# Layer 2's products get memory for a whole chunk, and TensorE runs each layer of a chunk in longer runs

**Trace summary.** How to read it: one execution, slowest core, us unless ns; L and a number is a source line. 1 busy time by engine, 2 the same in 40 slices (tenths; PEclk the granted TensorE clock), 3 DMA queues, 4 the chain that set the end, 5 groups by cost and what they waited for, 6 DMA issues and landing times.

```text
span 523.0 us, 6693 instructions
## 1 busy us (share of the span) xinstructions
PE 492.0 (94%) x2454; PEld 308.2 (59%) x2454; DVE 441.8 (84%) x328; ACT 307.9 (59%) x398; POOL 336.3 (64%) x145
## 2 busy tenths in 40 slices
PE   6797399999999999999999999999999999999998
PEld 2343156666666666666666666666666666666564
DVE  2393599998989898998979899898979899897885
ACT  1322538567494857659394766849385675938230
POOL 0012058869869696978969686986968697793310
PEclk9799699999999999999999999999999999999999
DMA  8999747380837547191825629093653819130000
GB/s 203 242 252 233 220 136 218 111 241 15 235 102 199 154 134 219 46 251 57 248 105 162 190 84 269 2 244 109 191 162 124 228 35 253 65 122 0 1 1 0
DMA packets 24668, 76.67 MB, mean 147 GB/s; under 512 B 4347, under 2 KB 6332, under 8 KB 22588
## 3 DMA queue, kind: packets, MB, share of 16 engines
q1 hardware_dynamic: 23108, 75.38, 51.8%
q10 hardware_dynamic: 1528, 0.87, 0.8%
HBM read 76.23 MB, written 0.00 MB: 146 GB/s over the span
## 4 chain that ended last, share of the span: by engine, by line
PE 55%; ACT 25%; issue 9%; DMA 5%; SPq 3%; DVE 3%; POOL 0%; DVEq 0%; ACTq 0%
PE acc L578 16%; ACT prev L455 10%; PE acc L629 9%; PE acc L607 9%; PE acc L609 8%; PE acc L608 8%; ACT z_hi L437 8%; PE acc L605 5%; ACT prev L448 3%; DMA w_sb<-w 3%; DMA fields<-xf 2%; DVE z L302 2%; ACT direct L462 2%; ACT prev L449 2%; SPq L224 1%
## 5 line engine op out<-in xcount | busy, mean ns | idle before, releaser
L302 DVE TENSOR_TENSOR z<-prev,fields 128x1024 f32<-128x1024 f32 (+2 forms) x224 | 364.4, 1674 | 61.8 <-PE acc L629 32.1
L420 POOL TENSOR_TENSOR z_lo<-z,z_hi 128x1024 fp32r<-128x1024 f32 x140 | 330.4, 2393 | 126.3 <-ACT z_hi L437 126.3
L437 ACT CAST z_hi<-z 128x1024 fp32r<-128x1024 f32 x140 | 146.1, 1044 | 129.1 <-DVE z L302 106.9
L629 PE MATMUL acc<-z,w_sb 128*64 128x256 f32 x1280 | 145.1, 382 | 0.3 <-DVE z L302 0.3
L607 PE MATMUL acc<-z_hi,w_hi 128*128 128x512 f32 x280 | 130.4, 466 | 9.6 <-ACT prev L455 9.4
L629 PEld LDWEIGHTS acc<-z,w_sb 128*64 128x64 f32 x1280 | 89.1, 137 | 54.7 <-issue 12.0
L578 PE MATMUL acc<-z,w_sb 120*128 120x512 f32 x224 | 106.7, 607 | 4.5 <-DVE z L293 4.5
L609 PE MATMUL acc<-z_hi,w_lo 128*128 128x512 f32 x280 | 110.4, 394 | 0.0
L608 PE MATMUL acc<-z_lo,w_hi 128*128 128x512 f32 x280 | 110.2, 394 | 0.0
L455 ACT ACTIVATE prev<-acc,bias_sb 32x512 f32<-32x512 f32 x128 | 82.5, 644 | 2.2
L607 PEld LDWEIGHTS acc<-z_hi,w_hi 128*128 128x128 f32 x280 | 52.7, 188 | 41.6 <-issue 15.7
(11 more groups left out here) (33 smaller groups left out, 49.8 us busy)
## 6 DMA issues: line engine op xcount, KB each, us to landing
shifted<-xs SPq DMA_DIRECT2D x48, 384.0 KB
fields<-xf SPq DMA_DIRECT2D x32, 512.0 KB, 5.1
fields<-xf SPq DMA_DIRECT2D x16, 1024.0 KB, 6.2
fields<-xf SPq DMA_DIRECT2D x32, 256.0 KB, 6.6
shifted<-xs SPq DMA_DIRECT2D x48, 96.0 KB
own<-xs SPq DMA_DIRECT2D x16, 192.0 KB
shifted<-xs SPq DMA_DIRECT2D x16, 192.0 KB
own<-xs SPq DMA_DIRECT2D x16, 48.0 KB
```

What stands on the lines that cost most here:

```text
L302: return nc.vector.tensor_tensor(z.rearrange("p (t n) -> p t n", n=CHUNK), prev[:, None, :].to_broadcast([128, b - a, CHUNK]), slot[:, at ...
L420: nc.gpsimd.tensor_tensor(z1_lo[:, slot, :], z1[:, slot, :], z1_hi[:, slot, :].bitcast(fp32), ALU.subtract).then_inc(z1_lo_made, 1)
L437: nc.scalar.copy(z1_hi[:, n % RING1, :], z1[:, n % RING1, :]).then_inc(z1_hi_made, 1)
L629: last = nc.tensor.matmul(acc[H * h:H * (h + 1), :], w2_sb[:, j * H:(j + 1) * H], z[:, at:at + HALF], start=g == 0 and t == a, stop=g == P ...
```

**Old kernel.**

| | before |
|---|---|
| time, median of 3 | 526.21 us (524.18 to 527.08) |
| profiled execution's own time / its span | 524.82 us / 523.0 us |
| PE busy | 492.0 us (94%) |
| DVE busy | 441.8 us (84%) |
| POOL busy | 336.3 us (64%) |
| ACT busy | 307.9 us (59%) |
| chain that ended last | PE 55%, ACT 25%, issue 9%, DMA 5% |
| DVE waiting for layer 2's matmuls (L629) | 32.1 us in 14 waits |
| PE waiting for `prev1` (L455) | 9.4 us in 13 waits |
| granted PE clock, mean | 0.984 |

**Reference program.**

```python
prev = x
direct = []
for w, b in ((w0, b0), (w1, b1), (w2, b2)):
    h = prev.shape[1]                    # 40, then 64, 64
    wr = w.reshape(128, h, 40)
    out = jnp.einsum('bhd,bmd,ohm->bod', prev, x, wr) + b[None, :, None]
    out = jax.nn.relu(out)
    prev = out[:, :64]
    direct.append(out[:, 64:])
return jnp.concatenate(direct, axis=1).sum(-1) @ wl.T
```

**Change tried.**

`z2` holds the 20 tiles of a chunk instead of three pieces of six, and the ring of the second part of the x fields shrinks from 3 to 2. On TensorE a turn is now: layer 2 of chunk c - 1 (all four pieces), five steps of layer 1 of chunk c + 1, layer 0 of chunk c + 2, the other five steps of layer 1. VectorE's and ScalarE's orders follow: VectorE makes the first two steps of layer 1 of the next chunk at the end of a turn. At the start the wait of TensorE for layer 2's weights moves from turn 0 to turn 1, and their load moves behind others. In the last chunk two steps of layer 1 are plain fp32 instead of six.

```diff
-PART_RINGS = (2, 3)
+PART_RINGS = (2, 2)
 PART_LOADS = (4, 1)
-WIDE = PARTS[0][1] - PARTS[0][0]
 PIECES = 4
-RING2 = 3
-WHOLE = {0: tuple(range(SPLITS)), 1: (0, 1, 2, 3), CHUNKS - 1: (0, 1, 3, 5, 7, 9)}
+WHOLE = {0: tuple(range(SPLITS)), 1: (0, 1, 2, 3), CHUNKS - 1: (5, 8)}
...
-        z2 = sb("z2", [128, RING2 * WIDE * CHUNK])
+        z2 = sb("z2", [128, T1 * CHUNK])
...
-            for r in range(2):
-                load_weights(sp, w2_sb, w2, H, w2_here, 0, r)
             load_own(2)
             load_shifted(2, 0)
+            load_shifted(2, 1)
             load_fields(1, 1)
-            for r in range(2):
-                load_weights(sp, w2_sb, w2, H, w2_here, 1, r)
-            for k in range(1, PAIRS):
-                load_shifted(2, k)
+            load_shifted(2, 2)
+            load_shifted(2, 3)
+            for h in range(2):
+                for r in range(2):
+                    load_weights(sp, w2_sb, w2, H, w2_here, h, r)
             for c in range(CHUNKS):
-                if c + 2 < CHUNKS:
-                    load_fields(c + 2, 1)
-                    load_fields(c + 2, 0)
                 if c + 3 < CHUNKS:
                     load_own(c + 3)
                     for k in range(PAIRS):
                         load_shifted(c + 3, k)
+                if c + 2 < CHUNKS:
+                    load_fields(c + 2, 0)
+                    load_fields(c + 2, 1)
...
-                if n == PIECES * LAST:
-                    dve.wait_ge(z0_used, PAIRS * CHUNKS)
-                elif n >= RING2:
-                    dve.wait_ge(z2_used, n - RING2 + (n < PIECES * LAST))
-                z, at = slot2(n)
-                product(z[:, at:at + (b - a) * CHUNK], prev1[r], q, a, b).then_inc(z2_made, 1)
+                if n >= PIECES:
+                    dve.wait_ge(z2_used, n - PIECES + 1)
+                at = (r * TX + a) * CHUNK
+                product(z2[:, at:at + (b - a) * CHUNK], prev1[r], q, a, b).then_inc(z2_made, 1)
...
+                def p1_next(s):
+                    if c + 2 < CHUNKS:
+                        product1(c + 2, s)
                 def p2(g):
-                    if 0 <= c < CHUNKS:
+                    if c < CHUNKS and (c, g) != (0, 0):
                         product2(c, g)
-                def p2_late(g):
-                    if 0 <= c - 1 < CHUNKS:
-                        product2(c - 1, g)
-                p2_late(2)
-                p2_late(3)
-                p1(0)
-                p1(1)
                 p1(2)
+                if c > 0:
+                    p0(0)
+                    p0(1)
                 p1(3)
+                p1(4)
+                if c == 0:
+                    p0(0)
+                    p0(1)
                 p2(0)
-                p1(4)
                 p1(5)
+                p0(2)
                 p2(1)
-                p0(0)
-                p0(1)
+                p0(3)
                 p1(6)
+                p1(7)
                 if c < CHUNKS:
                     sum01(c)
-                if 0 <= c - 1 < CHUNKS:
+                p1(8)
+                p1(9)
+                if c >= 1:
                     sum2(c - 1)
-                p1(7)
-                p0(2)
-                p1(8)
-                p0(3)
-                p1(9)
+                p2(2)
+                p2(3)
+                p1_next(0)
+                p1_next(1)
...
+            product2(0, 0)
+            product1(1, 0)
+            product1(1, 1)
...
-                    act.wait_ge(z1_made, SPLITS * (q - 1) + SIDE)
+                    last = max(s for s in range(SPLITS) if place(q - 1, s)[0] == 0)
+                    act.wait_ge(z1_made, SPLITS * (q - 1) + last + 1)
...
+                def hi(q, s):
+                    n = SPLITS * q + s
+                    if q < CHUNKS and not whole(n):
                         high_part(n)
-                hi(0)
-                if 0 <= c < CHUNKS:
+                inner = 0 < c < CHUNKS
+                if inner:
                     side_a1(c)
-                hi(1)
-                if 0 <= c < CHUNKS:
+                hi(c + 1, 2)
+                if inner:
                     direct1(c)
                     side_b1(c, 0)
                     side_b1(c, 1)
-                hi(2)
-                if 0 <= c < CHUNKS:
+                hi(c + 1, 3)
+                if inner:
                     side_b1(c, 2)
                     side_b1(c, 3)
-                hi(3)
-                if 0 <= c - 1 < CHUNKS:
+                hi(c + 1, 4)
+                hi(c + 1, 5)
+                if c >= 1:
                     evacuate2(c - 1)
-                if 0 <= c + 2 < CHUNKS:
-                    own_to_psum(c + 2)
-                hi(4)
-                hi(5)
-                hi(6)
-                hi(7)
-                hi(8)
-                hi(9)
-                if 0 <= c + 2 < CHUNKS:
-                    evacuate0(c + 2)
+                hi(c + 1, 6)
+                hi(c + 1, 7)
+                hi(c + 1, 8)
+                if c + 3 < CHUNKS:
+                    own_to_psum(c + 3)
+                if c + 2 < CHUNKS:
+                    side_a0(c + 2)
+                hi(c + 1, 9)
+                if c + 2 < CHUNKS:
+                    direct0(c + 2)
+                    side_b0(c + 2, 0)
+                    hi(c + 2, 0)
+                    side_b0(c + 2, 1)
+                    hi(c + 2, 1)
+                    side_b0(c + 2, 2)
+                    side_b0(c + 2, 3)
...
+            evacuate1(0)
             evacuate0(1)
+            own_to_psum(2)
...
-                    if 0 <= c + 2 < CHUNKS:
+                if c >= 1:
+                    for g in range(PIECES):
+                        sums2(c - 1, g)
+                if c + 1 < CHUNKS:
+                    for s in range(SIDE):
+                        sums1(c + 1, s)
+                if c + 2 < CHUNKS:
+                    for k in range(PAIRS):
                         sums0(c + 2, k)
-                def s1(s):
-                    if 0 <= c + 1 < CHUNKS:
+                if c + 1 < CHUNKS:
+                    for s in range(SIDE, SPLITS):
                         sums1(c + 1, s)
-                def s2(g):
-                    if 0 <= c < CHUNKS:
-                        sums2(c, g)
-                def s2_late(g):
-                    if 0 <= c - 1 < CHUNKS:
-                        sums2(c - 1, g)
-                s2_late(2)
-                s2_late(3)
-                s1(0)
-                s1(1)
-                s2(0)
-                s1(2)
-                s1(3)
-                s0(0)
-                s1(4)
-                s0(1)
-                s1(5)
-                s0(2)
-                s0(3)
-                s1(6)
-                s1(7)
-                s1(8)
-                s1(9)
-                s2(1)
...
-                if c == 0:
+                if c == 1:
```

More of the change, by code:

```diff
@@ L89, in cin_kernel @@
                        for h, (a, b) in enumerate(PARTS)]
-        z0 = sb("z0", [128, T0 * CHUNK])
+        z0 = sb("z0", [P0, T0 * CHUNK])
         z1 = sb("z1", [128, RING1, SPLIT * CHUNK])
@@ L165, in place @@
             return s // rest, SPLIT * (first + s % rest)
-        def slot2(n):
-            if n == PIECES * LAST:
-                return z0, 0
-            return z2, (n - (n > PIECES * LAST)) % RING2 * WIDE * CHUNK
         def parted(n):
@@ L293, in product0 @@
                 nc.vector.tensor_tensor(
-                    z0[0:P0, a * CHUNK:b * CHUNK].rearrange("p (t n) -> p t n", n=CHUNK),
+                    z0[:, a * CHUNK:b * CHUNK].rearrange("p (t n) -> p t n", n=CHUNK),
                     own_ps[:, None, :].to_broadcast([P0, b - a, CHUNK]),
@@ L500, in side_b1, with evacuate1 @@
                 side_b(1, acc1, prev1, prev1_made, quadrant)
+            def evacuate1(q):
+                side_a1(q)
+                direct1(q)
+                for quadrant in range(4):
+                    side_b1(q, quadrant)
             def evacuate2(q):
@@ L510, in turn @@
             def turn(c):
-                def hi(s):
-                    n = SPLITS * (c + 1) + s
-                    if 0 <= c + 1 < CHUNKS and not whole(n):
+                def hi(q, s):
+                    n = SPLITS * q + s
+                    if q < CHUNKS and not whole(n):
                         high_part(n)
-                hi(0)
-                if 0 <= c < CHUNKS:
+                inner = 0 < c < CHUNKS
+                if inner:
                     side_a1(c)
-                hi(1)
-                if 0 <= c < CHUNKS:
+                hi(c + 1, 2)
+                if inner:
                     direct1(c)
@@ L578, in sums0 @@
                     last = nc.tensor.matmul(acc0[:, :], w0_sb[:, t * O:(t + 1) * O],
-                                            z0[0:P0, t * CHUNK:(t + 1) * CHUNK],
+                                            z0[:, t * CHUNK:(t + 1) * CHUNK],
                                             start=t == 0, stop=t == T0 - 1)
```

(39 more changed lines are left out.)

**Estimate beforehand.** The prediction took TensorE to bound the kernel. From 526.2 us it subtracted 13 us for mid-run, 7 us for the start and 2 us for the end, giving 504 us, range 496 to 515.

**Effect.** Run time went down by 4.2%.

The changed kernel takes 503.27 us (501.84 to 504.53, four runs) against 525.19 us of the kernel before on the same chip: a ratio of 0.958, 95% interval 0.953 to 0.963. Its profiled execution took 501.84 us, with a span of 500.0 us against 523.0 us.

What follows compares the result with a forecast made beforehand.

Steps and rivals of the forecast that it cites:

- TensorE bounds mid-run, and 0.66 us a chunk of it is a wait for `prev1` that goes: Mid-run: of a 30.00 us chunk TensorE stands still only 0.66 us, waiting for `prev1`; the new order removes that.
- A second run of layer 2 costs 0.36 us for entry and exit: Mid-run on TensorE: each run of layer 2 costs about 0.36 us; two a chunk before, one after.
- 28.9 to 29.0 us a chunk, plus up to 0.3 us of new waits: Mid-run: a chunk gets 1.0 us shorter, 13 us over 13 chunks; new VectorE waits cost TensorE 0 to 0.3 us each chunk.
- The other engines keep up: Mid-run: VectorE has some 1.5 us left a chunk; GpSimd has 23.58 us of work, and four slots bridge its lag.
- the short waits expected in VectorE: Mid-run: a layer 0 sum emptied late and field loads into a ring of two; 0 to 0.3 us a chunk on TensorE.
- The strongest way to the other side: Mid-run: one GpSimd step exposed in each chunk, 31.3 us a chunk, kernel 536 us; chance 0.08 for slower by over 0.5%.
- The start gives 7 us, then held by VectorE and the DMA: Start: moving the 11.13 us weight wait lets layer 1 of chunk 1 start near 52 us; VectorE and DMA then limit; 7 us gain.
- The end gives 2 us: End: layer 1's last chunk has four plain steps fewer and a shorter wait for VectorE; 2 us gain.
- VectorE's wait of 2.45 us for a free piece goes: Mid-run: the larger memory removes VectorE's wait of 2.45 us for a free piece.

**Why the prediction was right.**

The main cause is the new order on TensorE, which runs all of layer 2 of the older chunk between layer 1 of one chunk and layer 1 of the next, and the memory is what lets the order stand. A chunk fell from 30.00 to 28.82 us, and the 13 chunks of mid-run gave 14.6 us of the 23.0. Memory for four pieces under the old order left the chunk at 30.00 us and the kernel at 526.5 us (with some us of a worse start in it, as that kernel had no plain fp32 steps in chunks 1 and 15); the new order with the old ring of three pieces made it 39.2 us and 650.7 us; and moving one piece of four tiles behind layer 1's first step, on TensorE alone, put the chunk back at 29.99 us and the kernel at 523.2 us (of these 20 us 13 chunks account for 15; the rest lies in the first chunk, and its cause is in part open). The new orders of VectorE and ScalarE were not tried by themselves.

- **TensorE bounds mid-run, and 0.66 us a chunk of it is a wait for `prev1` that goes.** Right. In the changed kernel ScalarE ends emptying layer 1's sums 0.93 us before TensorE starts the next ones. With 1.7 us less of layer 2 in front the wait came back as 0.79 us. The 0.66 us were read from one chunk; the 13 waits of the kernel before are 9.4 us together, 0.72 us each. This is the larger part of a chunk's 1.18 us.
- **A second run of layer 2 costs 0.36 us for entry and exit.** Right in kind, too dear: with the last of layer 2's 20 tiles moved behind layer 1's first step, and no wait in mid-run, a chunk took 29.11 us, so 0.29 us. Layer 0 in three runs cost nothing (28.79 us a chunk), as the forecast implied by pricing layer 2's runs alone. The Trainium skill, TensorEngine Tiling (Array Packing), section Key Properties, says that a change of tiling mode drains TensorE. Layer 2 is the only layer whose weights have 64 columns instead of 128, and the two runs agree with that rule: 0.29 us where the width of the tile changes, 0 where it doesn't. They don't show the drain itself, and layer 2's matmuls also move 256 columns instead of 512, which no run here tells apart from the width of the weights.
- **28.9 to 29.0 us a chunk, plus up to 0.3 us of new waits.** Measured 28.82 us. The step that was mis-sized is this term of the sum: 13 us forecast, 14.6 us measured, and none of the new waits reached TensorE. The wait and the run account for 1.0 us of the 1.18 (0.72 + 0.29); the last 0.2 us was not isolated. That the total came so near (503.3 us for a forecast of 504) is partly luck, as misses offset each other: in the traces mid-run gave 1.6 us more than its term, the end 0.2 more and the start 0.8 less, 23.0 us in all, and the medians fell by 21.9 us, where the sum had 22.
- **The other engines keep up.** Right: TensorE was busy 30.00 of 30 us in mid-run, and VectorE 28.66. Of the short waits expected in VectorE, the one for a layer 0 sum that is emptied late came, 0.9 us a chunk, and cost TensorE nothing; the one for a field load showed twice, late in the run, 0.65 us each. The strongest way to the other side, one step of GpSimd's exposed in each chunk, did not happen in mid-run. It did happen in turn 0, where five steps waited 0.46 to 0.93 us each for GpSimd.
- **The start gives 7 us, then held by VectorE and the DMA.** The size was near (6.2 us), the reason only half right. TensorE did start layer 1 of chunk 1 at 52.06 us, after 2.75 us for VectorE, but it was then held by GpSimd's steps of 2.35 us. And two effects of opposite sign hid in the 6.2 us. With the old loads and the old wait put back alone, layer 1 of chunk 2 started at 97.06 us, 3.2 us later than the 93.87 us of the kernel before. Both kernels run all 80 records of chunk 0's layer 2 ahead of that point. By the traces 0.9 us of the 3.2 is a later start of layer 1 of chunk 1 (61.45 against 60.57 us), and 2.9 us are three steps that start 2.35 us apart at GpSimd's pace, where the kernel before, which ran 24 of the 80 records early in turn 0, started them 1.4 us apart; a wait of 0.8 us for `prev1` is gone in exchange. So the new loads and the moved wait are worth 9.4 us in the trace (97.06 - 87.67), 7.5 us in the medians, and the new order gives some 3 us back there. The prediction had no term for the clock, and little of it shows: behind the wait of 11 us it was granted at 0.50, and 16 records took 9.60 us instead of 7.10, but only 1.3 us of these 2.5 reached the split matmuls behind them. The Trainium skill, TensorE: Matmul & The Clock Gate, section What's actually happening, names two states, 1.2 GHz after idling and 2.4 GHz when busy; the 0.50 of this stretch is the first, and the trace agrees.
- **The end gives 2 us.** Measured 2.2 us, but read from the trace alone; the plain steps of the last chunk weren't tried by themselves.
- **VectorE's wait of 2.45 us for a free piece goes.** It shrank to 0.33 us, and this was worth nothing by itself: with memory alone a chunk still had 2.66 us of its idle time (2.67 before), all of it in waits for ScalarE. The Trainium skill, Perfetto Trace Analysis, section Optimization Strategy, says that a gap that repeats on the engine that should be saturated can mean too little memory. The gap was regular and did come from memory, but on an engine that TensorE paced.

**What to carry to other kernels.**

Where one accumulator must be emptied before the next sums of the same layer can start, put work of another layer between them that lasts longer than the emptying, all of it in one run; here 8.8 us of matmuls covered 7.9 us, and 7.1 us were too few. The regular wait of an engine that another one paced only changed its releaser here when it was removed, so look for the wait on the pacing engine. Memory can be worth nothing under one order and be the condition of the other: change both, and judge them together.

**What the runs showed of the hardware.**

- After a wait of 8.28 us in every chunk TensorE's granted clock stood at 0.50 for the next 4 us, 1.2 GHz of 2.4, and split matmuls of 512 columns started 0.43 us apart instead of 0.23. A wait of that length cost about 2 us more than itself (39.2 us a chunk = 28.8 + 8.3 + 2.1). Waits of 0.66 to 0.79 us in every chunk left the clock at 1.00.
- Single waits: behind 4.47 us the granted clock was 0.50 for the next 4 us, and that chunk took 2.3 us longer (32.31 against 29.99). Behind 2.47 us for `prev1` it was 0.50 too, in the kernel with one tile moved; behind 2.75 us for VectorE in turn 0 of the changed kernel it was 1.00. So the length of a wait alone didn't tell what followed it.
- Switching between fp32 matmuls of 120 x 128 weights and split fp32r ones of 128 x 128 cost nothing that the record starts show. Entering and leaving a run of 128 x 64 ones cost 0.29 us.
